# Node tiles of 125 nodes in 128 lanes, and windows of 128 edges for five destination nodes, in a graph layer with a mixture of experts

## The chip, the cores and the metric

The kernel runs on one core of one Trainium2 chip. The metric is the device time of one execution in microseconds (us).

## The reference

There are 3125 nodes with 256 features and 53,125 directed edges (`src`, `dst`), sorted by `dst`. Cut to what matters:

```python
# graph layer, on layernorm(x); edges get one more self loop per node
deg  = segment_sum(ones, src, N);  r = rsqrt(deg)
out  = segment_sum((r[src] * r[dst])[:, None] * (x @ W.T)[dst], src, N)
x    = x + out
# expert layer, on t = layernorm(x): eight experts, the two likeliest of each node
p    = softmax(t @ router_w.T);  rw, re = top_k(p, 2);  rw /= rw.sum()
y    = t + sum_e combine[:, e] * (gelu(t @ w1[e] + b1[e]) @ w2[e] + b2[e])
x    = x + y
```

## The kernel before, in words

Nodes lie in `NT` = 25 tiles `X[:, t, :]` of 128 lanes: node n is lane n % 128 of tile n // 128. The last tile holds 53 nodes, its other lanes are zeros (a GpSimd memset ahead of all loads, L569). `NP` = 3200 is the number of lanes.

**Start** (0 to 104 us of the span). SyncE loads the edges, the small weights and `X` (L472 to L484). VectorE forms for each edge the value `dst * NP + src` (L845 to L847), which SyncE writes to a table in DRAM (L489). The edges are cut into *windows*: window g takes the 128 edges from the first one whose destination is at least `GROUP * g`, with `GROUP` = 4 and `NG` = 25 * 32 = 800 windows. To find the starts, VectorE compares in `NH` = ceil(NG / 128) = 7 rounds (L864, L865), GpSimd gathers `NH` blocks of the table (L610), and VectorE scans, compares and sums them (L918 to L922); GpSimd gathers the windows (`NH` indirect DMAs, L617), and TensorE and VectorE work out how many rounds the main stage needs: as many as the fullest window has lots of 128 edges (L1344, L930 to L945). Around this VectorE builds one-hot rows of the sources (L894) whose products on TensorE (L1333) are the degrees. Then 25 tiles of features `H` are computed (L1355, L1365). ScalarE computes the layernorm sums from `X` meanwhile (L712 to L723) and waits for the degrees (L727).

**Window keys** (104 to 112 us). TensorE transposes the gathered windows (L1421, `NH` transposes), VectorE takes them apart into the low 7 bits (lane of the source) and a key (source tile and destination within the group), in passes over `NG` columns (L1016 to L1023).

**Main stage** (112 to 308 us). For each destination tile t, VectorE builds in two halves one-hot rows `hotlow` and `hotkey` of 16 windows each (`onehots`, L1034); TensorE multiplies the two per window, 128 by 100 columns (L1397, 32 windows per tile in 8 sets of 4, each set into one PSUM bank); ScalarE copies each set to `CNT` (L750); a DMA transpose on SyncE's queue turns `CNT` into `AT`, the counts of edges between tiles (L501; two buffers of `CNT`, so the copies of tile t wait for the transpose of tile t-2). From tile 6 on TensorE also does *aggregates*: `AT` times `H` in ten matmuls of 256 columns (L1379), five aggregates per tile step, one after every second set, and VectorE adds each to `X` (L1043). The order of these is written out by hand in `step` and in VectorE's loop.

**Routing** (308 to 405 us). In five chunks of five tiles: normalise (L1083), transpose and multiply with the router's weights, choose two experts (`pick`, L1104 to L1131), rank each node within its expert (`place`, L1136 to L1143), and ten indirect DMAs per chunk on GpSimd's queue send the rows to their experts' regions in DRAM (L676). `pick` and `place` are chains in which VectorE waits for each of its own instructions. For the last tile of the last chunk `live` and `dead` take the empty lanes out (L1121, L1138).

**Experts** (405 to 523 us): 56 tiles of 128 rows through two matmul layers (L1492, L1504); results go back to DRAM at row `2 * lane number + k` of `ybuf` (L685). **End** (523 to 556 us): SyncE loads `yplanes` in five chunks (L551), VectorE adds both planes to `X` (L1288, L1290), and SyncE writes `out` (L556 by chunk; the last tile, with 53 nodes, in two more DMAs, L558 and L559, of 48 rows and 5).

Of the kernel before, what the change touches and what calls it, by code (L numbers as in the profile page):

```python
# [19 lines left out]
ALU = mybir.AluOpType  # L20
# [6 lines left out]
def gnn_moe(nc, x, src, dst, W, router_w, w1, b1, w2, b2, out):  # L27
# [6 lines left out]
    FULL = N // P  # L34
    TAIL = N - FULL * P
    GROUP = 4
    GPT = P // GROUP
# [4 lines left out]
    SETW = 4  # L42
    SPT = GPT // SETW
    SD = SETW * GROUP
    STEP = 16
    STEPS = GPT // STEP
    SPS = STEP // SETW
# [16 lines left out]
    CONSTS = 14  # L64
    assert NT % BT == 0 and NB % 2 == 1 and EP >= E and KD == 2 and NT * P == NP

    ctx = ExitStack()
    with ctx:
        def sb(name, shape, dt):
            return ctx.enter_context(nc.sbuf_tensor(name, shape, dt))  # L70
# [47 lines left out]
        hotlow = arena[:, o:o + STEPS * STEP * P].rearrange("p (s w c) -> p s w c", s=STEPS, w=STEP)  # L118
        o += STEPS * STEP * P
# [78 lines left out]
        hotkey = late(P, [STEPS, STEP, COLS], F16)  # L198
# [74 lines left out]
        keytab = sb("keytab", [P, NT, GROUP], F16)  # L273
# [140 lines left out]
        ZEROS = NE + 1 + -(-2 * (NP - N) // P)  # L414
# [50 lines left out]
        def _(sp):  # L465
# [3 lines left out]
            sp.wait_ge(s_pad, 3)  # L469
# [9 lines left out]
            for a in range(0, FULL, 6):  # L479
                sp.dma_start(X[:, a:a + 6, :],  # L480
                             x[a * P:(a + 6) * P, :].rearrange("(t p) c -> p t c", p=P)).then_inc(s_x, 16)
            cut = TAIL // 16 * 16
            sp.dma_start(X[0:cut, FULL, :], x[FULL * P:FULL * P + cut, :]).then_inc(s_x, 16)
            sp.dma_start(X[cut:TAIL, FULL, :], x[FULL * P + cut:N, :]).then_inc(s_x, 16)  # L484
# [65 lines left out]
            for c in range(NB):  # L550
                sp.dma_start(yplanes[:, c * BT:(c + 1) * BT, :, :], planes[:, c * BT:(c + 1) * BT, :, :]).then_inc(s_planes[c], 16)  # L551
            for c in range(NB):
                sp.wait_ge(s_fin, (c + 1) * BT)
                n = BT if c < NB - 1 else BT - 1
                t = c * BT
                sp.dma_start(out[t * P:(t + n) * P, :].rearrange("(t p) c -> p t c", p=P),  # L556
                             X[:, t:t + n, :]).then_inc(s_out, 16)
# [978 lines left out]
```

## Time and profile before

| | |
|---|---|
| median of 3 runs | 557.83 us (557.57 to 558.0) |
| the profiled execution | 558.0 us, its span 556.1 us |
| mean granted TensorE clock | 0.818 of full |
| busy share: TensorE, VectorE, ScalarE, GpSimd | 70%, 74%, 44%, 31% |
| chain that ended last, by engine | TensorE 56%, VectorE 23%, DMA 6%, issue 6% |

The columns of rows 1 below end with the granted clock as a share of full, the mean busy share of 16 DMA engines, and GB/s. The span runs from the first to the last instruction or transfer; the time of an execution has 1.9 us more around it. Busy shares are means over stages with different limits, so they say little of what one stage is worth. "L" numbers are lines of the kernel before. PE is TensorE, DVE VectorE, ACT ScalarE, POOL GpSimd, SP SyncE; SPq is SyncE's issuing of DMAs. The chain that ended last is followed back from the last instruction, at each step to what released it.

### The profile page before, as it was taken

How to read it: one execution, taken by the hardware profiler on the slowest of the kernel's cores; microseconds unless marked ns; L12 is line 12 of the kernel's file. 1: busy time of each engine (PE TensorE's matmuls, PEld its weight loads, DVE VectorE, ACT ScalarE, POOL GpSimd, SP SyncE). 2: the span in 40 equal slices, each digit the busy share in tenths (PEclk: the TensorE clock that was granted, in tenths of full speed). 3: DMA queues.
4: the chain of work that ended last, by engine and by line, in shares of the span. 5: the costliest groups of instructions: out<-in, count | busy, mean ns of one | idle time of the engine just before them, and what ended most of it. 6: DMA issues, size and time to landing. Idle time of an engine off the chain costs nothing.

```text
span 556.1 us, 12450 instructions
## 1 busy us (share of the span) xinstructions
PE 390.3 (70%) x3866; PEld 328.8 (59%) x3866; DVE 413.2 (74%) x928; ACT 247.0 (44%) x627; POOL 173.1 (31%) x213
## 2 busy tenths in 40 slices
PE   2254999457899999999999655440049999999200
PEld 1153877345799999999988544440037777777100
DVE  3999966699799999999557888669954555455196
ACT  0791079348455555555300222471036676767100
POOL 4135036540000000000000105776707788555300
PEclk9999589756799999999999655555559999999755
DMA  6301000047776765746690301222537668775396
GB/s 205 101 22 31 1 1 0 11 102 166 119 162 93 151 122 95 146 96 144 119 302 3 96 1 67 107 99 84 183 58 121 135 144 152 146 137 101 121 392 215
DMA packets 141510, 63.26 MB, mean 114 GB/s; under 512 B 122426, under 2 KB 134400, under 8 KB 141324
## 3 DMA queue, kind: packets, MB, share of 16 engines
q1 hardware_dynamic: 131660, 48.33, 38.4%
q0 software_dynamic: 5760, 14.14, 8.0%
q10 hardware_dynamic: 4032, 0.03, 0.7%
q8 instruction: 34, 0.56, 0.4%
q14 instruction: 24, 0.20, 0.1%
HBM read 16.99 MB, written 18.76 MB: 64 GB/s over the span
## 4 chain that ended last, share of the span: by engine, by line
PE 56%; DVE 23%; DMA 6%; issue 6%; ACT 4%; POOL 2%; SPq 2%; POOLq 0%; ACTq 0%; DVEq 0%
PE bank L1379 25%; PE bank L1492 8%; PE bank L1504 7%; PE bank L1397 5%; PE bank L1365 4%; DMA arena<-arena 3%; PE bank L1333 3%; DVE X L1288 2%; DVE X L1290 2%; DVE second L894 2%; DVE emax L1156 2%; PE bank L1355 1%; POOL dispatched_rows L676 1%; PE bank L1437 1%; ACT arena L750 1%
## 5 line engine op out<-in xcount | busy, mean ns | idle before, releaser
L1379 PE MATMUL bank<-arena 128*128 128x256 f16 x1250 | 150.2, 274 | 1.5 <-DMA arena<-arena 1.5
L1379 PEld LDWEIGHTS bank<-arena 128*128 128x128 f16 x1250 | 118.7, 98 | 15.0 <-issue 1.8
L750 ACT ACTIVATE arena<-bank 128x400 f16<-128x400 f32 x200 | 88.3, 507 | 82.4 <-PE bank L1397 75.8
L1492 PE MATMUL bank<-arena 128*128 128x128 f16 x672 | 62.3, 230 | 27.2 <-DMA arena<-dispatched_rows 24.5
L1043 DVE SCALAR_TENSOR_TENSOR X<-bank,rsdown,X 128x256 f32<-128x256 f32 x125 | 58.1, 481 | 31.1 <-PE bank L1379 31.1
L1492 PEld LDWEIGHTS bank<-arena 128*128 x672 | 49.6, 100 | 40.0 <-issue 29.6
L685 POOL DMA_INDIRECT expert_rows<-arena x56 | 56.9, 1016 | 44.7 <-DVE arena L1269 33.7
L1397 PE MATMUL bank<-second,arena 128*128 128x100 f16 x800 | 58.0, 224 | 16.4 <-DVE second L1034 12.7
L1260 DVE SCALAR_TENSOR_TENSOR arena<-arena 128x256 f16<-128x256 f32 x56 | 27.7, 494 | 48.5 <-ACT arena L821 45.1
L676 POOL DMA_INDIRECT dispatched_rows<-arena x50 | 49.8, 995 | 43.9 <-DVE arena L1143 27.4
L1397 PEld LDWEIGHTS bank<-second,arena 128*128 128x128 f16 x800 | 50.2, 106 | 21.6 <-ACT arena L750 10.5
L1034 DVE TENSOR_TENSOR arena<-iotah,second 128x2048 f16<-128x2048 f16 x50 | 60.9, 1219 | 1.5 <-PE bank L1397 1.4
L638 POOL MEMSET done<- 1x1 f32 x1 | 0.1, 89 | 190.5 <-DVE X L1043 190.5
L816 ACT ACTIVATE arena<-bank,arena 128x128 f32<-128x128 f32 x112 | 45.1, 453 | 28.6 <-PE bank L1492 25.0
L1504 PE MATMUL bank<-arena 128*128 x336 | 48.5, 280 | 2.4 <-DVE arena L1260 1.8
L1034 DVE TENSOR_TENSOR second<-keytab,second 128x1600 f16<-128x1600 f16 x50 | 49.3, 985 | 0.0
L1504 PEld LDWEIGHTS bank<-arena 128*128 128x128 f16 x336 | 28.0, 98 | 14.7 <-issue 4.1
L1333 PE MATMUL bank<-second 128*64 128x50 f16 x416 | 24.7, 222 | 11.0 <-DVE second L894 10.4
L1333 PEld LDWEIGHTS bank<-second 128*64 128x64 f16 x416 | 22.1, 147 | 13.8 <-DVE second L894 13.5
L1269 DVE SCALAR_TENSOR_TENSOR arena<-bank,arena 128x256 f32<-128x256 f32 x56 | 26.8, 479 | 3.5 <-issue 2.9
L821 ACT ACTIVATE arena<-arena 128x256 f16<-128x256 f32 x56 | 28.4, 508 | 1.8
L894 DVE TENSOR_TENSOR second<-iotah,second 128x1024 f16<-128x1024 f16 (+1 forms) x52 | 28.7, 618 | 0.1
(275 smaller groups left out, 514.9 us busy)
## 6 DMA issues: line engine op xcount, KB each, us to landing
arena<-expert_rows SPq DMA_DIRECT2D x5, 1280.0 KB, 12.2
second<-in_L_ffn_w SPq DMA_DIRECT2D x16, 256.0 KB, 4.0
X<-in_x SPq DMA_DIRECT2D x4, 768.0 KB
out<-X SPq DMA_DIRECT2D x4, 640.0 KB
dispatched_rows<-arena SPq DMA_DIRECT2D x9, 130.0 KB
arena<-in_L_ffn_b SPq DMA_DIRECT2D x1, 1024.0 KB, 5.4
arena<-dispatched_rows SPq DMA_TRANSPOSE x56, 3.1
expert_rows<-arena POOLq DMA_INDIRECT x56, 3.1
```

What stands on the lines that cost most here:

```text
L676: pool.indirect_dma_start(xs, bass.IndirectOffsetOnAxis(posI[:, t, w:w + 1], 0), rows16[:, c % RB, q, :].bitcast(I32), None, bounds_check= ...
L685: pool.indirect_dma_start(ybuf, bass.IndirectOffsetOnAxis(idxI[:, j:j + 1], 0), ysb[:, j % YR, :], None, bounds_check=2 * NP - 1, oob_is_e ...
L750: act.activation(CNT[:, t % 2, :].rearrange("p (a d) -> p a d", a=NT)[:, :, g * SD:(g + 1) * SD], bank[g % CB][:, 0:NT * SD].rearrange("p ...
L816: act.activation(hidf[:, j % 2, f * P:(f + 1) * P], bank[j % HB][:, f * P:(f + 1) * P], ACT.Gelu, bias=b1t[:, f, j:j + 1], scale=tab[:, 0, ...
L894: last = dve.tensor_tensor(hot[:, b % DR, :, :].rearrange("p w (c b) -> p w c b", b=2), iotah[:, 0:c].rearrange("p (c b) -> p c b", b=2).u ...
L1034: last = dve.tensor_tensor(hot[:, s, :, :].rearrange("p w (c b) -> p w c b", b=2), table.rearrange("p (c b) -> p c b", b=2).unsqueeze(1).t ...
L1043: dve.scalar_tensor_tensor(X[:, a, :], half_slot(n), rsdown[:, a:a + 1], X[:, a, :], ALU.mult, ALU.add).then_inc(s_aa, 1)
L1333: last = mm(bank[7][0:DL, 0:DH], srclows[:, b % DR, c, :], srchighs[:, b % DR, c, :], start=False, stop=False)
L1379: last = mm(half_slot(n), AT[:, d % (2 * BT), c * BT + q, :], H[:, s, d, :], start=(j == 0 and s == 0), stop=(j == BT - 1 and s == 1))
L1397: last = mm(bank[g % CB][:, 0:NT * SD].rearrange("p (a d) -> p a d", a=NT)[:, :, w * GROUP:(w + 1) * GROUP], hotlow[:, g // SPS, g % SPS * ...
L1492: last = mm(bank[j % HB][:, f * P:(f + 1) * P], wparts[:, bass.ds(expert[j], 1), 0, sw, k * D + f * P:k * D + (f + 1) * P].rearrange("p e ...
L1504: last = mm(bank[3 + j % 4][:, 0:D], hid[:, j % HB, sh, k * P:(k + 1) * P], wparts[:, bass.ds(expert[j], 1), 1, sw, k * D:(k + 1) * D].rea ...
```

## The change

A tile holds `TN` = 125 nodes in lanes 0 to 124; lanes 125 to 127 of every tile are padding. A source's lane number becomes `src + 3 * (src // 125)`. A window serves five destination nodes: 25 windows per tile, 625 in all, `NH` = 5. The sets of a tile are of 4, 3, 3, 3, 3, 3, 3, 3 windows, its halves of 13 and 12; a key has 125 columns (`COLS`), and `hotkey` rows are padded to 126. Loads of `X` and `yplanes` and the stores of `out` go by five tiles in two DMAs, of 112 lanes and of 13. The zeros of the padding lanes of `X` come by one DMA of 3 lanes by 100 pieces of 256 bytes, after a wait for the constants, instead of the memset; those of `CNT` by a memset among the constants. `live` and `dead` are applied to all chunks. The two DMAs that cleared the unused end of `ybuf` go. The diff, cut:

```diff
-    GROUP = 4
-    GPT = P // GROUP
+    TN = N // NT
+    CUT = TN // 16 * 16
+    GROUP = 5
+    GPT = TN // GROUP
...
-    SETW = 4
-    SPT = GPT // SETW
-    STEP = 16
+    KEYS = COLS + COLS % 2
+    PER125 = 4195
+    SETS = (4, 3, 3, 3, 3, 3, 3, 3)
+    STEP = (sum(SETS[:SPS]), sum(SETS[SPS:]))
@@ sync
-            sp.wait_ge(s_pad, 3)
+            sp.wait_ge(s_pad, 2)
...
-            for a in range(0, FULL, 6):
-                sp.dma_start(X[:, a:a + 6, :], ...
-            sp.dma_start(X[0:cut, FULL, :], ...
-            sp.dma_start(X[cut:TAIL, FULL, :], ...
+            for a in range(0, NT, BT):
+                part = rows_of(x[a * TN:(a + BT) * TN, :])
+                sp.dma_start(X[0:CUT, a:a + BT, :], part[0:CUT]).then_inc(s_x, 16)
+                sp.dma_start(X[CUT:TN, a:a + BT, :], part[CUT:TN]).then_inc(s_x, 16)
+            sp.wait_ge(s_const, CONSTS)
+            sp.dma_start(X[TN:P, :, :].rearrange("p t (a c) -> p (t a) c", c=P // 2),
+                         zerosh[TN:P, :].bitcast(F32).unsqueeze(1).to_broadcast([P - TN, NT * D // (P // 2), P // 2])).then_inc(s_x, 16)
...
-            for a in range(2 * N, 2 * NP, P):
-                n = min(P, 2 * NP - a)
-                sp.dma_start(ybuf[a:a + n, :], zrow[0:n, 0:D].bitcast(F32)).then_inc(s_zero, 16)
...
-                sp.dma_start(yplanes[:, c * BT:(c + 1) * BT, :, :], planes[:, c * BT:(c + 1) * BT, :, :]).then_inc(s_planes[c], 16)
+                at = slice(c * BT, (c + 1) * BT)
+                sp.dma_start(yplanes[0:CUT, at, :, :], planes[0:CUT, at, :, :]).then_inc(s_planes[c], 16)
+                sp.dma_start(yplanes[CUT:TN, at, :, :], planes[CUT:TN, at, :, :]).then_inc(s_planes[c], 16)
...
+                sp.dma_start(part[0:CUT], X[0:CUT, t:t + BT, :]).then_inc(s_out, 16)
+                sp.dma_start(part[CUT:TN], X[CUT:TN, t:t + BT, :]).then_inc(s_out, 16)
-            sp.dma_start(out[FULL * P:FULL * P + cut, :], X[0:cut, FULL, :]).then_inc(s_out, 16)
-            sp.dma_start(out[FULL * P + cut:N, :], X[cut:TAIL, FULL, :]).then_inc(s_out, 16)
@@ gpsimd
-            pool.memset(X[:, FULL, :], 0.0).then_inc(s_pad, 1)
...
-            const(pool.tensor_copy(keytab[:], keytabf[:]))
+            const(pool.memset(keytab[:, COLS:KEYS], -5.0))
+            const(pool.tensor_copy(keytab[:, 0:COLS], keytabf[:].rearrange("p t g -> p (t g)")))
+            const(pool.memset(CNT.rearrange("p s (a d) -> p s a d", a=NT)[:, :, :, TN:P], 0.0))
@@ scalar
-                    act.activation(CNT[:, t % 2, :].rearrange("p (a d) -> p a d", a=NT)[:, :, g * SD:(g + 1) * SD],
-                                   bank[g % CB][:, 0:NT * SD].rearrange("p (a d) -> p a d", a=NT),
+                    first, sd = GROUP * sum(SETS[:g]), GROUP * SETS[g]
+                    act.activation(CNT[:, t % 2, :].rearrange("p (a d) -> p a d", a=NT)[:, :, first:first + sd],
+                                   bank[g % CB][:, 0:NT * sd].rearrange("p (a d) -> p a d", a=NT),
@@ vector
+            link(dve.tensor_scalar(esrc[:], fsrc[:], float(PER125), None, ALU.mult))
+            link(dve.tensor_scalar(esrc[:], esrc[:], 19, None, ALU.arith_shift_right))
+            link(dve.scalar_tensor_tensor(fsrc[:], esrc[:], float(P - TN), fsrc[:], ALU.mult, ALU.add))
             dve.scalar_tensor_tensor(eval_[:], fdst[:], float(NP), fsrc[:], ALU.mult, ALU.add).then_inc(s_val, 1)
...
-                    win = bass.ds(t * GPT + s * STEP, STEP)
+                    win = bass.ds(t * GPT + s * STEP[0], STEP[s])
...
-                if c == NB - 1:
-                    link(dve.tensor_scalar(picked[:, BT - 1, :], picked[:, BT - 1, :], live[:], None, ALU.mult))
+                link(dve.tensor_scalar(picked[:], picked[:], live[:], None, ALU.mult))
...
-                if c == NB - 1:
-                    link(dve.tensor_scalar(ranks[:, BT - 1, :], ranks[:, BT - 1, :], dead[:], None, ALU.add))
+                link(dve.tensor_scalar(ranks[:], ranks[:], dead[:], None, ALU.add))
@@ tensor
-                        for w in range(SETW):
+                        for w in range(SETS[g]):
...
-                                      hotlow[:, g // SPS, g % SPS * SETW + w, :], hotkey[:, g // SPS, g % SPS * SETW + w, :],
+                                      hotlow[:, s, first + w, :], hotkey[:, s, first + w, 0:COLS],
```

## Rows read from the trace of the kernel before

**Rows 1.** Windows view, five stretches: length, busy us of PE, PEld, DVE, ACT, POOL, clock, DMA.
```profile
104.20:111.70 7.50, 1.43 (x7) 0.97 (x7) 5.92 (x11) 0.00 (x0) 4.19 (x4) 0.54 0.11 28
111.70:142.10 30.40, 18.40 (x200) 14.89 (x200) 28.75 (x28) 19.92 (x48) 5.12 (x4) 0.56 0.69 149
...
146.70:272.50 125.80, 125.80 (x1501) 115.32 (x1498) 111.04 (x163) 65.70 (x147) 0.00 (x0) 1.00 0.64 119
...
336.90:404.60 67.70, 20.35 (x114) 19.48 (x112) 54.47 (x212) 22.27 (x55) 49.73 (x50) 0.50 0.31 112
...
529.00:552.10 23.10, 0.00 (x0) 0.00 (x0) 22.11 (x50) 0.00 (x0) 0.00 (x0) 0.50 0.89 331
```

**Rows 2.** Timeline, one tile step of the saturated stretch: start, length, engine, line.
```profile
241.55 0.52 PE L1397 MATMUL bank<-second,arena 128*128 128x100 f16 x8
...
241.92 1.25 PE L1379 MATMUL bank<-arena 128*128 128x256 f16 x10
...
243.01 0.52 PE L1397 MATMUL bank<-second,arena 128*128 128x100 f16 x8
```

**Rows 3.** Lines view, start: busy, mean ns, idle before and its releasers.
```profile
L610 POOL DMA_INDIRECT arena<-edge_table,cgI x7 | 7.9, 1128 | 13.2 <-DVE cgI L867 11.4 <-issue 1.8
L864 DVE TENSOR_SCALAR second<-bank,thr 128x416 f32<-128x416 f32 x7 | 4.6, 651 | 0.3
L865 DVE TENSOR_REDUCE cg<-second 128x1 f32<-128x416 f32 x7 | 4.1, 586 | 0.2
L847 DVE SCALAR_TENSOR_TENSOR second<-second 104x512 f32<-104x512 f32 x1 | 0.7, 693 | 0.0
L727 ACT ACTIVATE deg<-bank 64x25 f32<-64x25 f32 x2 | 0.4, 186 | 28.0 <-PE bank L1350 28.0
L882 DVE TENSOR_SCALAR second<-second 128x416 int32<-128x416 int32 x1 | 0.4, 376 | 0.0
L569 POOL MEMSET X<- 128x256 f32 x1 | 0.3, 320 | 0.1
```

**Rows 4.** Chain that ended last, 0 to 112 us: start, length, what.
```profile
37.93 2.33 DVE arena L918 x7
40.28 1.10 DVE arena L920
...
42.75 3.15 PE bank L1344 x14
...
47.59 0.57 issue
...
104.36 1.44 PE bank L1421 x7
...
108.02 1.00 DVE second L1020
```

**Rows 5.** Lines view, the one-hot rows of the main stage.
```profile
L1034 DVE TENSOR_TENSOR arena<-iotah,second 128x2048 f16<-128x2048 f16 x50 | 60.9, 1219 | 1.5 <-PE bank L1397 1.4
...
L1034 DVE TENSOR_TENSOR second<-keytab,second 128x1600 f16<-128x1600 f16 x50 | 49.3, 985 | 0.0
```

**Rows 6.** Chain that ended last, 112 to 145 us.
```profile
118.50 6.36 DMA arena<-arena
...
136.59 5.42 DMA arena<-arena
...
142.14 2.31 PE bank L1379 x10
```

**Rows 7.** Timeline, routing: GpSimd's longest wait, and the instruction `dead`.
```profile
378.82 0.97 POOL L676 DMA_INDIRECT dispatched_rows<-arena  x1 [2.78 <-DVE arena L1096]
...
388.10 0.23 DVE L1138 TENSOR_SCALAR arena<-arena 128x8 f32<-128x8 f32 x1
```

**Rows 8.** Timeline, the last two stores.
```profile
552.54 0.50 SPq L558 DMA_DIRECT2D out<-X  x1
553.09 0.92 SPq L559 DMA_DIRECT2D out<-X  x1
```

More of the change, by code:

```diff
@@ L41, in gnn_moe @@
     COLS = GROUP * NT
-    SETW = 4
-    SPT = GPT // SETW
-    SD = SETW * GROUP
-    STEP = 16
-    STEPS = GPT // STEP
-    SPS = STEP // SETW
+    KEYS = COLS + COLS % 2
+    PER125 = 4195
+    assert all(s * PER125 >> 19 == s // TN for s in range(NP)) and NP * PER125 < 1 << 24
+    SETS = (4, 3, 3, 3, 3, 3, 3, 3)
+    SPT = len(SETS)
+    STEPS = 2
+    SPS = SPT // STEPS
+    STEP = (sum(SETS[:SPS]), sum(SETS[SPS:]))
+    STEPW = max(STEP)
     NS = NT * SPT
@@ L63, in gnn_moe @@
     EPS = 1e-5
-    CONSTS = 14
-    assert NT % BT == 0 and NB % 2 == 1 and EP >= E and KD == 2 and NT * P == NP
+    CONSTS = 16
+    assert NT % BT == 0 and NB % 2 == 1 and EP >= E and KD == 2 and TN * NT == N and GPT * GROUP == TN == 125 and sum(SETS) == GPT
     ctx = ExitStack()
@@ L197, in gnn_moe @@
         hself = late(P, [5, D], F32)
-        hotkey = late(P, [STEPS, STEP, COLS], F16)
+        hotkey = late(P, [STEPS, STEPW, KEYS], F16)
         winI = late(P, [NG], I32)
@@ L1287, in _ @@
                     dve.wait_ge(s_xup, t + 1)
-                    link(dve.scalar_tensor_tensor(X[:, t, :], yplanes[:, t, 0, :], cw[:, t, 0:1], X[:, t, :],
-                                                  ALU.mult, ALU.add))
-                    dve.scalar_tensor_tensor(X[:, t, :], yplanes[:, t, 1, :], cw[:, t, 1:2], X[:, t, :],
-                                             ALU.mult, ALU.add).then_inc(s_fin, 1)
+                    for k in range(2):
+                        add = dve.scalar_tensor_tensor(X[0:TN, t, :], yplanes[0:TN, t, k, :], cw[0:TN, t, k:k + 1],
+                                                       X[0:TN, t, :], ALU.mult, ALU.add)
+                        if k == 0:
+                            link(add)
+                    add.then_inc(s_fin, 1)
         @block.tensor
@@ L1395, in step @@
                         pe.wait_ge(s_cc, r * NS + n)
-                        for w in range(SETW):
-                            last = mm(bank[g % CB][:, 0:NT * SD].rearrange("p (a d) -> p a d", a=NT)[:, :, w * GROUP:(w + 1) * GROUP],
-                                      hotlow[:, g // SPS, g % SPS * SETW + w, :], hotkey[:, g // SPS, g % SPS * SETW + w, :],
+                        s, first = g // SPS, sum(SETS[g // SPS * SPS:g])
+                        for w in range(SETS[g]):
+                            last = mm(bank[g % CB][:, 0:NT * GROUP * SETS[g]].rearrange("p (a d) -> p a d", a=NT)[:, :, w * GROUP:(w + 1) * GROUP],
+                                      hotlow[:, s, first + w, :], hotkey[:, s, first + w, 0:COLS],
                                       start=True, stop=True)
```

34 lines of the change are left out of this document (13 added, 21 removed).

## The prediction

> **What bounds the kernel now.** I cut the span where the page's slices change character and asked the windows view who is busy in each stretch. From 146.7 to 272.5 us TensorE is busy for all of 125.80 us at full clock, with VectorE at 111.04 and ScalarE at 65.70 [rows 1]: here only TensorE's own time counts. From 111.7 to 142.1 us VectorE is at 28.75 of 30.40 and the clock at 0.56 [rows 1], but the chain of waits runs through the DMA transposes of tiles 0, 2 and 4 with ScalarE's copies between them, up to the first aggregate at 142.14 [rows 6]. At the start the chain is VectorE nearly throughout [rows 4]. In the routing GpSimd's 50 indirect DMAs take 49.73 of 67.70 us [rows 1], one behind the other, and wait at length only for the fourth chunk, for VectorE [rows 7]. At the end VectorE is busy 22.11 of 23.10 us [rows 1].
>
> So 25 windows instead of 32 per tile are worth little where the multiplications are: 25 times 125 columns is 3125, where 32 times 100 is 3200. What shrinks is what goes by windows: VectorE's `hotlow` rows, and all that has `NG` columns or `NH` rounds.
>
> **Start.** The memset ahead of the edge loads goes: 0.32 us [rows 3], all on the path, since SyncE waits for it. Three instructions of 512 columns are added between the edges and `eval_`, on the path of everything: a scalar one of 416 columns took 0.38, so 0.45 twice for 512, and the third 0.69 like L847 [rows 3]; with 0.04 between links, **+1.7**. `NH` 7 to 5 takes away two pairs of 0.65 and 0.59 [rows 3], with the links **-2.6**. Two of seven scans of 2.33 go, -0.67 [rows 4]. One VectorE column costs 1.03 ns (800 in 0.99 us, 896 in 1.09 [rows 4], fixed part taken out by the difference); L920, L921 and L931 lose 256 columns each, L933 and L935 175, in all 1118, -1.15. Four of the fourteen passes of L1344 go, -0.9 on TensorE, of which VectorE waits only at the "issue" of 0.57 before its next one-hot row [rows 4]; I take -0.3, between 0 and -0.6. Together these last, **-2.1**.
>
> The loads of `X` and the DMA of the padding lie on SyncE's queue ahead of the edge table's store. I cost them at nothing. ScalarE, which needs `X`, later waits 28.0 us for the degrees [rows 3]: that covers any likely lateness of `X`. GpSimd's first gather, which needs the table, waited 11.4 us for `cgI` [rows 3], and two of seven gathers of 1.13 us go. The price if this cover is gone: each microsecond by which the table is late beyond it.
>
> **Window keys.** Two of seven transposes go, -0.41 [rows 4]. VectorE's 5.92 us [rows 1] are mostly passes over 800 columns, now 625; less a fixed 0.15 each (2048 in 1.219 and 1600 in 0.985 [rows 5] leave 0.15 at no columns) and with their overlap, -0.9. **-1.3.**
>
> **Main stage to the first aggregate.** The path is tile 0's one-hot rows, products and copies, then three transposes and two tiles' copies. By 0.522 ns a column [rows 5], a tile has 6350 columns instead of 7296: -0.49. TensorE and ScalarE carry 3125 columns per tile instead of 3200, at about 1 ns a column 0.08 for each of three tiles on the path, and the first tile's last set is of 3 windows: -0.3. The transposes move the same bytes. **-0.8.** After the first tile VectorE's saving lies beside the transposes (6.36 and 5.42 us [rows 6]) and is worth nothing.
>
> **Saturated stretch.** Eight set matmuls last from 241.55 to 241.92, 46 ns each; ten aggregates from there to 243.01, 109 ns each [rows 2]. The operation wanted, 125 columns, lies between 100 and 256. If a matmul cost what it does per column at 256, 53 ns, a tile took 1.33 us for 1.47; the other end is the 109 of a 256-column one. It is nearest to the 100-column row, so I interpolate: 56 ns, 25 of them 1.40 us, -0.07 per tile, and with 19 tiles beside aggregates **-1.3** (-2.7 at 53 ns). The set of four after which an aggregate starts only shifts work within the step.
>
> A page speaks against this. The Trainium skill, "TensorE: Matmul & The Clock Gate", section "Back-to-back issue gap", says that a stream in which each matmul brings its own weights sustains about 81 ns at 128 columns. This trace disagrees for 100 columns, with weights of their own, at 46 ns; by the page the 25 would take 2.03 us and the stretch 10 us more.
>
> **Routing.** `live` and `dead` are now chain links in all chunks and go over 40 columns: the present one takes 0.23, 0.26 to its successor [rows 7]; I take 0.24. GpSimd's last wait is for the fourth chunk [rows 7], behind which it runs without a wait of that size; the fourth chunk's positions lie behind four `pick` and `place`, eight new links: **+1.9**. They delay `normalise_chunk`, and through it TensorE and ScalarE, so nothing of it is covered; if ScalarE's copies ended last in a chunk, it would be 1 at least.
>
> **End.** One of three stores behind the last add goes; the last two took 0.50 and 0.92 to issue [rows 8]. The bytes behind the last add grow from 565 to 625 KB. **-0.4**, between 0 and -0.9. The adds themselves, the 56 expert tiles, their rows and their order stay. The two `ybuf` clears that go had no one waiting.
>
> **Sum.** -0.3 + 1.7 - 2.6 - 2.1 - 1.3 - 0.8 - 1.3 + 1.9 - 0.4 = -5.2. The profiled execution took 558.0, which is 0.2 above the median of the runs; from the median, 557.83 - 5.2 = 552.6.
>
> **Rivals.** *More is gained.* TensorE at 53 ns gives -1.4 more. The first transpose took 6.36 us where a later one took 5.42 [rows 6], while GpSimd, busy 5.12 us in this stretch [rows 1], still gathered windows beside it; with five gathers for seven, up to -1. Against it: a first one may be long for itself. 550.0 to 551; chance 0.17.
>
> *The table is late.* SyncE issues ten loads of `X` for six, then 300 pieces of 256 bytes on few DMA engines, then the table. If the first gather then waits 3 us more than its cover, most of what the rounds gave is lost: 555.5. For it: more pieces stand before the table. Against it: the 11.4 us [rows 3]. 0.12.
>
> *The strips of 13 lanes* (slower). If the DMA of 13 lanes ran on one engine, that engine would carry at the end 5 times 130 KB of planes and 65 KB of `out` beside its share of the rest (525 KB), 1500 KB in place of 600. In the last stretch 16 engines moved 331 GB/s at a share of 0.89 [rows 1], 23 GB/s for each: 65 us instead of 26, the end some 35 us later, about 587. It decides below four engines: on n engines the strips add 42/n us to the 23 of the rest, against 26 now, 2.5 of slack (0.11 of 23.1 us) and the 5.2 gained. For it: no row shows a strip of this kind. Against it: the loads of 48 and 5 rows of before hold no one up. 0.05. The Trainium skill, "DMA: Bandwidth & Descriptors", section "Why a DMA increments its semaphore by 16 and not by 1", has a transfer run on the largest number up to 16 that divides its outermost size: 13 here, each with the 40 pieces of before, and the sum unchanged. No row here shows it.
>
> *A set matmul costs more than its columns* (slower): it would decide from 67 ns, where 25 take 1.68 us and eat the other 3.9 us; at the 109 of the 256-column one, +24 us, 578. 0.03. A second round of windows would double the main stage; but the fullest five destinations of the reference's inputs have 114 edges, so it doesn't come.
>
> **The numbers.** The forecast, 551 to 555, has 0.61, and 0.02 is left for what I don't see. A measurement here can tell about 0.2%, 1.1 us, from no change. Faster than that 0.87; within it 0.05, from the late table at its worst; slower 0.08. The range runs from the gains at their bounds, 549.0, to the late table, 556.0.
>
> **What would show it.** The degrees' last product 3.3 us earlier; the first aggregate 5.4 earlier; the saturated stretch shorter by about 1.3, with 25 matmuls per tile of 56 ns; the last dispatch only 4.8 earlier than before; a first wait for planes as long as before. Wrong it would be if a wait for `edge_table` or for the strips appeared in the chain, or if ScalarE's copies of 15 and 20 columns per tile were slower than those of 16.

## The result, and the profile after

The changed kernel took **565.61 us** (median of 4 runs, 564.32 to 566.23) against 557.86 of the kernel before (4 runs, 557.57 to 558.0): ratio 1.0132, 95% interval 1.0115 to 1.0149. It is 1.3% slower; 552.6 was forecast, and 556.0 was the top of the range. The profiled execution has a span of 563.8 us, 7.7 more than before, at a mean granted clock of 0.829.

The sum below comes from cutting both spans at the same events. Last set is the end of the last set of products (taken at the start of the aggregate behind it), dispatch the start of an indirect DMA of the routing, return the start of the last row DMA of the experts.

| stretch | before | after | difference | forecast |
|---|---|---|---|---|
| start to first aggregate | 142.14 | 137.05 | -5.1 | -5.4 |
| first aggregate to last set | 130.3 | 134.6 | +4.3 | -1.3 |
| last set to last dispatch | 131.1 | 134.3 | +3.2 | +1.9 |
| last dispatch to last return | 117.2 | 117.1 | -0.1 | 0 |
| last return to end of span | 35.3 | 40.7 | +5.4 | -0.4 |

The windows view of the kernel after, with the counterparts of the last two of rows 1 (the second is cut at 559.50, where the adds end):

```profile
336.70:406.00 69.30, 20.32 (x114) 19.45 (x112) 55.96 (x216) 22.27 (x55) 48.78 (x50) 0.50 0.30 106
...
533.00:559.50 26.50, 0.00 (x0) 0.00 (x0) 22.47 (x50) 0.00 (x0) 0.00 (x0) 0.50 1.05 267
```

In the second row VectorE does the same 50 adds as before, in 22.47 us, but within 26.50 instead of 23.10, and the DMA engines are busier while they move less, 267 GB/s instead of 331. The chain that ended last, with the window keys, from the transposes of the windows to the first one-hot row of the main stage; then one group from the lines view, and its counterpart from the timeline of the kernel before:

```profile
101.39 1.31 PE bank L1429 x5
...
107.29 1.46 DVE second L1030
108.87 0.10 DVE arena L1041
```

```profile
L1029 DVE CAST second<-second 128x1250 f16<-128x1250 int32 x1 | 1.5, 1455 | 0.0
```

```profile
109.66 0.99 DVE L1022 CAST second<-second 128x1600 f16<-128x1600 int32 x1
```

**The window keys did not shrink**: 7.5 us from 101.39 to 108.87, where it was 7.3 from 104.36 [rows 4] to 111.70 [rows 1]. Two casts that write each window's value twice take 1.46 and 1.45 us for 1250 columns, where they took 0.99 each for 1600. From there to the first aggregate it is 28.2 us instead of 30.4. Most of that lies in the first DMA transpose; ScalarE, in the timelines of before and after, resumes when it has landed:

```profile
124.95 6.64 ACT L750 ACTIVATE arena<-bank 128x400 f16<-128x400 f32 x16 [2.64 <-DMA arena<-arena]
```

```profile
120.27 3.32 ACT L754 ACTIVATE arena<-bank 128x500 f16<-128x500 f32 x8 [1.57 <-DMA arena<-arena]
```

That is 6.4 us after the transpose's start at 118.50 [rows 6] before, and 5.0 after its start at 115.25 now.

The timeline of the saturated stretch, the counterpart of rows 2:

```profile
237.88 0.65 PE L1405 MATMUL bank<-second,arena 128*128 128x125 f16 x7
238.36 1.26 PE L1386 MATMUL bank<-arena 128*128 128x256 f16 x10
239.46 0.58 PE L1405 MATMUL bank<-second,arena 128*128 128x125 f16 x6
239.87 1.26 PE L1386 MATMUL bank<-arena 128*128 128x256 f16 x10
```

Start to next start, six set matmuls take 0.41 us and seven 0.48: **69 ns each, where eight took 0.37, 46 each** [rows 2]. Ten aggregates still take 1.10, 110 ns each. A tile's set matmuls went from 32 times 46 ns, 1.47 us, to 25 times 69, 1.73; the tile step from 6.90 to 7.19 us. So 22% fewer matmuls cost 18% more.

The start, in GpSimd's part of the timeline; the bracket is the idle time before and what ended it:

```profile
25.10 1.14 POOL L613 DMA_INDIRECT arena<-edge_table,cgI  x1 [10.82 <-DMA edge_table<-padrow]
...
30.62 2.81 POOL L613 DMA_INDIRECT arena<-edge_table,cgI  x1 [0.31 <-issue]
```

The first gather now waits for the edge table and no longer for its indices, and the last takes 2.81 us where the others take 0.94 to 1.26. SyncE's queue in the timeline shows why the table is late:

```profile
13.01 0.95 SPq L488 DMA_DIRECT2D X<-zerosh  x1
14.09 5.12 SPq L494 DMA_DIRECT2D edge_table<-second  x1
```

The table's store held the queue for 5.12 us; before it started at 12.80 and took 0.31. The chain that ended last has both in it, the transfer of the table's second part and the last gather:

```profile
19.26 4.98 DMA edge_table<-padrow
30.62 6.96 DMA arena<-edge_table,cgI
```

And the end, from the timeline of all engines:

```profile
529.02 4.71 SPq L555 DMA_DIRECT2D arena<-expert_rows  x1
533.07 4.67 DVE L1294 SCALAR_TENSOR_TENSOR X<-arena,X 125x256 f32<-125x256 f32 x10 [12.11 <-DMA arena<-expert_rows]
...
538.48 4.67 DVE L1294 SCALAR_TENSOR_TENSOR X<-arena,X 125x256 f32<-125x256 f32 x10 [0.74 <-DMA arena<-expert_rows]
...
554.79 4.67 DVE L1294 SCALAR_TENSOR_TENSOR X<-arena,X 125x256 f32<-125x256 f32 x10 [0.49 <-DMA arena<-expert_rows]
```

Before every chunk of five tiles VectorE now waits for planes: 12.11 us for the first (10.40 before) and 0.49 to 0.99 for each later one, 3.04 for the four; the chunks come 5.2 to 5.7 us apart, and its own work on one is 4.67. Before, it was busy 22.11 of 23.10 us [rows 1].

### The profile page after: what moved, and what is told of

It is laid out like the page before. It is cut to its first block, busy times and chain, and to the rows that moved or that the text cites. A ratio compares the mean times of both kernels' runs of the same rounds, so it can differ in the third digit from the quotient of the medians.

```text
span 563.8 us, 12099 instructions
## 1 busy us (share of the span) xinstructions
PE 393.6 (70%) x3685; PEld 330.6 (59%) x3685; DVE 404.7 (72%) x933; ACT 248.7 (44%) x627; POOL 170.0 (30%) x208
## 4 chain that ended last, share of the span: by engine, by line
PE 52%; DVE 16%; DMA 9%; issue 7%; SPq 6%; ACT 5%; POOL 3%; ACTq 0%; POOLq 0%; DVEq 0%
PE bank L1386 24%; PE bank L1500 8%; PE bank L1405 7%; PE bank L1512 6%; DMA arena<-expert_rows 4%; PE bank L1340 3%; DMA arena<-arena 2%; PE bank L1372 2%; DVE emax L1161 2%; POOL dispatched_rows L679 1%; PE bank L1445 1%; DMA arena<-edge_table,cgI 1%; SPq L555 1%; ACT second L745 1%; DVE second L901 1%
## 5 line engine op out<-in xcount | busy, mean ns | idle before, releaser
L1386 PEld LDWEIGHTS bank<-arena 128*128 128x128 f16 x1250 | 121.3, 100 | 13.4 <-issue 0.6
L754 ACT ACTIVATE arena<-bank 128x500 f16<-128x500 f32 (+1 forms) x200 | 89.8, 520 | 83.1 <-PE bank L1405 78.2
L1050 DVE SCALAR_TENSOR_TENSOR X<-bank,rsdown,X 128x256 f32<-128x256 f32 x125 | 59.3, 481 | 41.3 <-PE bank L1386 41.3
L1405 PE MATMUL bank<-second,arena 128*128 128x125 f16 x625 | 63.8, 257 | 14.8 <-DVE second L1041 10.3
L820 ACT ACTIVATE arena<-bank,arena 128x128 f32<-128x128 f32 x112 | 45.1, 453 | 28.5 <-PE bank L1500 25.2
L1041 DVE TENSOR_TENSOR arena<-iotah,second 128x1664 f16<-128x1664 f16 (+1 forms) x50 | 49.5, 991 | 3.2 <-PE bank L1405 3.1
L1041 DVE TENSOR_TENSOR second<-keytab,second 128x1638 f16<-128x1638 f16 (+1 forms) x50 | 48.6, 971 | 0.0
L1512 PEld LDWEIGHTS bank<-arena 128*128 128x128 f16 x336 | 27.5, 97 | 14.7 <-issue 4.7
L1294 DVE SCALAR_TENSOR_TENSOR X<-arena,X 125x256 f32<-125x256 f32 x50 | 22.5, 483 | 16.0 <-DMA arena<-expert_rows 15.1
```

The source lines that it names most:

```text
L754: act.activation(CNT[:, t % 2, :].rearrange("p (a d) -> p a d", a=NT)[:, :, first:first + sd], bank[g % CB][:, 0:NT * sd].rearrange("p (a ...
L820: act.activation(hidf[:, j % 2, f * P:(f + 1) * P], bank[j % HB][:, f * P:(f + 1) * P], ACT.Gelu, bias=b1t[:, f, j:j + 1], scale=tab[:, 0, ...
L1041: last = dve.tensor_tensor(hot[:, s, 0:STEP[s], :].rearrange("p w (c b) -> p w c b", b=2), table.rearrange("p (c b) -> p c b", b=2).unsque ...
L1050: dve.scalar_tensor_tensor(X[:, a, :], half_slot(n), rsdown[:, a:a + 1], X[:, a, :], ALU.mult, ALU.add).then_inc(s_aa, 1)
L1386: last = mm(half_slot(n), AT[:, d % (2 * BT), c * BT + q, :], H[:, s, d, :], start=(j == 0 and s == 0), stop=(j == BT - 1 and s == 1))
L1405: last = mm(bank[g % CB][:, 0:NT * GROUP * SETS[g]].rearrange("p (a d) -> p a d", a=NT)[:, :, w * GROUP:(w + 1) * GROUP], hotlow[:, s, fir ...
```

## The experiments

Three losses had to be explained: the set matmuls, the end, the routing; the start is looked at behind them. Variants of the kernel after are compared with the kernel before on the same chip (there 558.56, 558.68 and 559.23 us in three groups of runs). The start varies between executions: in the kernel after and the next three variants, whose start is the same up to a DMA that no one waits for, the first aggregate came at 137.05, 137.81, 138.17 and 138.76 us. So a stretch is compared with the same stretch, not with its place in the span.

### What a set matmul costs

Four theories: this number of columns is just dear (N); the distance between rows of `hotkey` (126) matters (A); the 25 pieces of five columns in which a product is laid into its PSUM bank do (W); or it is something that lies beside the matmul in the kernel, and not its form (L). The first run measures the forms alone, 96 matmuls of each with weights of their own, between series of 30 matmuls of 256 columns.

> Leaves out all of the reference's work and writes rows of x as output; it only issues series of 96 matmuls, each with its own 128x128 weights, between series of 256-column ones, at full clock. In the changed kernel a 125-column matmul takes 68 to 70 ns, in the one before a 100-column matmul 46. Theory W (writes to PSUM in runs of 5 columns with gaps are what costs): the form 125 columns, runs of 5, takes 68 to 70 whatever the stride of the moving rows, the form with 125 contiguous PSUM columns 54 to 56, and 120 columns in runs of 5 about 65. Theory A (the moving rows begin at odd multiples of 4 bytes, 252 bytes apart): 68 to 70 for stride 126 in either PSUM form, 54 to 56 for stride 128 in either. Theory L (neither; what the load of weights leaves over, or what lies beside it in the kernel): all forms of 125 columns at 54 to 56 here. Theory N (the step lies at the number of columns itself): all forms of 125 and 124 columns at 68 to 70.

Measured at TensorE's full clock (1.00 granted in both runs of forms), as the distance from one series to the next over 96. The timeline of TensorE, with the series of 125 columns in pieces of five and the same flat, that is, in one piece:

```profile
48.99 6.92 PE L59 MATMUL bank<-moving,weights 128*128 128x125 f16 x96
55.74 3.46 PE L43 MATMUL bank<-wide,weights 128*128 128x256 f16 x30
59.03 5.62 PE L66 MATMUL bank<-moving,weights 128*128 128x125 f16 x96
64.49 3.44 PE L43 MATMUL bank<-wide,weights 128*128 128x256 f16 x30
```

125 columns in pieces of five: (55.74 - 48.99) / 96 = 70.3 ns. The same, flat: 56.9, and 55.0 at a distance of 128. At a distance of 128 the pieces of five stay at 70.3. 120 columns in pieces of five: 67.8. 100 columns in pieces of four and flat: 45.0 and 45.1; 128 in pieces of four and flat: 55.8 both. The distance of 126 costs 1.9 ns where the product is flat, and nothing where it is in pieces. So W holds, N, A and L fall as the cause of the 69 ns, and the pieces cost only where they are of five. In the kernel that is tried by two edits. The first lays each product into the bank in one piece and lets ScalarE's copy put the columns in order:

```diff
-  mm(bank[g % CB][:, 0:NT * GROUP * SETS[g]].rearrange("p (a d) -> p a d", a=NT)[:, :, w * GROUP:(w + 1) * GROUP],
+  mm(bank[g % CB][:, w * COLS:(w + 1) * COLS],
...
-  act.activation(CNT[:, t % 2, :].rearrange("p (a d) -> p a d", a=NT)[:, :, first:first + sd],
-                 bank[g % CB][:, 0:NT * sd].rearrange("p (a d) -> p a d", a=NT),
+  act.activation(CNT[:, t % 2, :].rearrange("p (a d) -> p a d", a=NT)[:, :, first:first + sd].rearrange("p a (w d) -> p a w d", d=GROUP),
+                 bank[g % CB][:, 0:NT * sd].rearrange("p (w a d) -> p a w d", a=NT, d=GROUP),
```

> The changed kernel, but each window's product goes to 125 contiguous PSUM columns and ScalarE puts the order right when it copies. Theory W: six set matmuls take 0.33 us instead of 0.41, a tile step 6.83 us instead of 7.17, the stretch of 19 such steps 6 us less, the time 559 to 560, unless ScalarE's copies get slower by more than the 3 us per tile step that it has spare. Theories A, L and N: set matmuls as in the changed kernel, 565.6 within 1 us.

**559.89 us, ratio 1.0024 (1.0011 to 1.0038)**: 0.0108 less than the change, about 6 us, and 0.0085 less than the next kernel, on the same chip, 4.7 us. The timeline of TensorE:

```profile
237.03 0.50 PE L1405 MATMUL bank<-second,arena 128*128 128x125 f16 x6
237.37 1.25 PE L1386 MATMUL bank<-arena 128*128 128x256 f16 x10
238.46 0.50 PE L1405 MATMUL bank<-second,arena 128*128 128x125 f16 x6
```

Six in 0.34 us, 57 ns each. First aggregate to last set took 129.0 us, against 130.3 before and 134.6 to 135.5 in the runs with pieces. ScalarE's copies did not get dearer (510 ns for a set of three windows and 587 for one of four, in both). The second edit keeps the pieces and sets the rows of `hotkey` 128 apart:

```diff
-  hotkey = late(P, [STEPS, STEPW, KEYS], F16)
+  hotkey = late(P, [STEPS, STEPW, P], F16)[:, :, :, 0:KEYS]
```

> The changed kernel with the rows of hotkey 128 columns (256 bytes) apart instead of 126, and nothing else. Theory A: set matmuls at 55 ns, tile step 6.83 us, time 559 to 560. Theories W, L and N: no change, 565.6 within 1 us.

565.13 us, 1.0109 (1.0092 to 1.0127), set matmuls unchanged: theory A falls. What it is in the pieces was asked in a second run of forms, all at a distance of 128:

> Leaves out all of the reference's work, as mm_forms did; series of 96 matmuls at full clock, all with moving rows 256 bytes apart, which differ in the number of columns and in the length of the runs in which they go to PSUM. Known from mm_forms: 100 columns 45 ns in runs of 4 and contiguous, 128 columns 56 in both, 125 columns 55 contiguous and 70 in runs of 5, 120 columns in runs of 5 68. Theory Q (PSUM takes writes in aligned quads of columns, so a run that isn't a whole number of quads costs extra): 100 columns in runs of 5, about 59, in runs of 10 about 50, in runs of 20 and 4 45; 120 columns in runs of 3 and 6 over 60, in runs of 4 and 8 53; single columns of 128 by far the slowest; runs of 25 and 7 a little over the contiguous. Theory R (each new run costs about 1.5 cycles whatever its length): 100 columns in runs of 5 45 plus 12, but then runs of 4 should have cost 15 more and did not, so only if it begins above 4. Theory O (only odd lengths cost): runs of 5, 3, 7, 25 and 1 slow, runs of 6, 10 and 2 at the contiguous 45 and 53.

The timeline of TensorE, with 100 columns in pieces of five and of twenty, 120 in pieces of three, 128 in single columns:

```profile
49.64 5.64 PE L59 MATMUL bank<-moving,weights 128*128 128x100 f16 x96
55.10 3.46 PE L43 MATMUL bank<-wide,weights 128*128 128x256 f16 x30
...
73.42 4.40 PE L83 MATMUL bank<-moving,weights 128*128 128x100 f16 x96
77.66 3.44 PE L43 MATMUL bank<-wide,weights 128*128 128x256 f16 x30
80.94 6.88 PE L91 MATMUL bank<-moving,weights 128*128 128x120 f16 x96
87.64 3.45 PE L43 MATMUL bank<-wide,weights 128*128 128x256 f16 x30
...
115.88 10.64 PE L123 MATMUL bank<-moving,weights 128*128 128x128 f16 x96
126.32 3.48 PE L43 MATMUL bank<-wide,weights 128*128 128x256 f16 x30
```

| columns | length of a piece | ns a matmul |
|---|---|---|
| 100 | 2, 4, 10 or 20 | 44.2 |
| 100 | 5 | 56.9 |
| 120 | 4, 6 or 8 | 52.5 |
| 120 | 3 | 69.8 |
| 126 | 7 | 66.5 |
| 125 | 25 | 57.9 |
| 128 | 1 | 108.8 |

Every even length is free, down to two columns; every odd one costs, and it costs by the piece: 12.7 ns for 20 pieces of five and 15.3 for 25 (70.3 against 55.0, from the first run), 2.9 for 5 of 25, 0.6 ns each; 17.3 for 40 pieces of three and 53.0 for 128 single columns, 0.4 each. Of the theories written ahead of it, only that of odd lengths holds. The Trainium skill, "Advanced Engine Details and Errata", section "PSUM Cachelines", asks that every two consecutive elements be contiguous, since two fp32 values share a line; these runs agree, with 44.2 against 56.9 ns. The same section's harder sentence, that any pattern that isn't contiguous slows matmuls, they don't bear out: 44.2 ns in pieces of two.

### The end: loads of 112 lanes and 13

The theory: the two-part loads are slower than one of 128 lanes. The rival: what is left behind the last add. The edit loads all 128 lanes, and one DMA clears the padding rows of `ybuf`:

```diff
-  sp.dma_start(yplanes[0:CUT, at, :, :], planes[0:CUT, at, :, :]).then_inc(s_planes[c], 16)
-  sp.dma_start(yplanes[CUT:TN, at, :, :], planes[CUT:TN, at, :, :]).then_inc(s_planes[c], 16)
+  sp.dma_start(yplanes[:, at, :, :], planes[:, at, :, :]).then_inc(s_planes[c], 16)
...
+  sp.dma_start(ybuf.rearrange("(t r) d -> t r d", t=NT)[:, 2 * TN:2 * P, :],
+               zrow[0:NT, 0:D].bitcast(F32).unsqueeze(1).to_broadcast([NT, 2 * (P - TN), D])).then_inc(s_zero, 16)
```

> The changed kernel with the planes loaded as before, all 128 lanes in one DMA per chunk (and one DMA more that clears the rows of the padding lanes in ybuf, early). Theory S (strips of 13 lanes: few SBUF ports or DMA engines for the bytes of the strip, so that the queue is held up by each): the first chunk lands 6.1 us after its issue as before instead of 7.9, the chunks follow VectorE at 4.6 us instead of 5.4, and the last stretch is 4 to 5 us shorter, 561; the strips of out are still there and may keep 1 us. Theory D (the last stretch is short of DMA throughput because 7 lanes per engine use it worse, not because of strips in the loads): 1 to 2 us less at most, 564.

**561.69 us, 1.0055 (1.0038 to 1.0072)**, 0.0054 or 3.0 us less than the kernel with `hotkey` rows 128 apart on the same chip. The timeline of its end:

```profile
526.76 7.89 SPq L556 DMA_DIRECT2D arena<-expert_rows  x5
532.80 23.01 DVE L1295 SCALAR_TENSOR_TENSOR X<-arena,X 125x256 f32<-125x256 f32 x50 [10.29 <-DMA arena<-expert_rows]
```

The first chunk lands 6.0 us after its issue (7.9 after the change), the 50 adds run without one wait, and last return to end is 35.6 us, as before (35.3). In the six profiles of kernels that load in two parts it is 39.3 to 40.7, and 39.3 in the one that the 3.0 us are measured against: the edit is worth 3.8 to 5.1 us of this stretch, and the total is nearer to the lower end. The stores of `out` still go as 112 and 13 lanes, and cost at most 0.3 us beside the adds. The forms of DMA alone, each awaited before the next:

> Leaves out all of the reference's work. Single DMAs, one after the other, each twice and each awaited: loads of planes by 5 tiles of 2 KB per lane, and stores of 1 KB per lane, for 128, 112, 125 and 120 lanes, for strips of 13 lanes at lane 112, at 64 and at 0, of 16 and 8 lanes at 112, and 112 and 13 together. Theory S (a strip of 13 lanes is slow for its bytes): the strip of 130 KB takes over half of the time over the fixed part that the 1120 KB of 112 lanes take. Ports (the strip's lanes are next to each other, and it is the SBUF side that is narrow): strips of 13 at any lane take the same, 16 lanes about 16/13 of it. Engines (few DMA engines carry the strip): 13 lanes take longer than 16 lanes, and 125 lanes several times longer than 128. If strips take only the fixed part of a DMA (about 2 us), Theory S falls, and the loss lies in what follows them in the queues.

SyncE's queue in the timeline; issue to next issue is what each took. Loads of 2 KB times 5 a lane: the second of two of 128 lanes (L31, to L33) and of 112 (L35, to L37), the first of 13 lanes (L37, to L39) and the first of 125 (L49, to L51):

```profile
7.67 0.40 SPq L31 DMA_DIRECT2D tile<-in_L_ffn_w  x1
13.37 0.34 SPq L33 DMA_DIRECT2D tile<-in_L_ffn_w  x1
19.73 0.33 SPq L35 DMA_DIRECT2D tile<-in_L_ffn_w  x1
26.03 0.36 SPq L37 DMA_DIRECT2D tile<-in_L_ffn_w  x1
28.95 0.31 SPq L39 DMA_DIRECT2D tile<-in_L_ffn_w  x1
...
43.65 0.27 SPq L49 DMA_DIRECT2D tile<-in_L_ffn_w  x1
55.69 0.27 SPq L51 DMA_DIRECT2D tile<-in_L_ffn_w  x1
```

| lanes | load, us | store of half the bytes, us |
|---|---|---|
| 128 | 5.7 | 3.3 |
| 120 | 8.2 | 4.1 |
| 112 | 6.3 | 3.6 |
| 125 | 12.1 | 6.8 |
| 112 and 13 | 7.5 to 7.8 | 3.9 |
| 16 | 2.95 | 2.1 |
| 13 | 2.9 | 2.0 |

Alone, the strip of 13 lanes is no slower than 16 lanes, 2.9 us, at lane 0, 64 or 112 alike, and a DMA of 8 lanes takes 2.8: the theory that a strip is slow for its bytes, as written ahead of this run, falls. **But the two parts together are slow, 7.5 to 7.8 us for fewer bytes than take 5.7, and both have a share in it**: the 112 lanes take 6.3 us for seven eighths of the bytes, 0.6 more than all, and the strip behind them adds 1.2 to 1.5. How much of the loss in the kernel is either's, or comes from ten loads in the queue instead of five, stays open, since the edit takes all of it away at once. A single DMA of 125 lanes takes twice the time. The Trainium skill, "DMA: Bandwidth & Descriptors", section "Why a DMA increments its semaphore by 16 and not by 1", puts a transfer on the largest number of engines up to 16 that divides its lanes: 5 for 125, which these 12.1 us fit in kind. But it gives 16 for 112 and 15 for 120, and neither 6.3 nor 8.2 us follows from that.

### The routing: two more links in four chunks

The kernel before, with `picked` times one and `ranks` plus zero in the chunks that had no such link:

```diff
+                else:
+                    link(dve.tensor_scalar(picked[:], picked[:], all_live[:], None, ALU.mult))
...
+                else:
+                    link(dve.tensor_scalar(ranks[:], ranks[:], none_dead[:], None, ALU.add))
```

> The kernel before, with the two links live and dead added to all chunks with values that change nothing (factor 1, summand 0, over 40 columns), and two small instructions ahead of the first chunk. In the changed kernel the way from the first dispatch to the last grew by 2.6 us and the first dispatch came 0.56 later relative to its stretch. Theory K (the links alone do it): eight links of 0.28 and two small ones of 0.2, the first to the last dispatch 2 to 2.6 us longer, the time 2.4 to 3.2 us over the kernel before, ratio 1.005. Rival (the excess over 1.9 comes from padding lanes or from other parts of the change): 1.5 to 2 us.

562.1 us, **1.0065 (1.0043 to 1.0087)**: 3.4 to 3.6 us, for eight links and for two small instructions ahead of the first chunk that make the one and the zero. By these the first dispatch comes 1.0 us later behind the last set, where the change made it 0.6. Its windows view from the first dispatch to the last, and under it GpSimd's wait for the fourth chunk in its timeline:

```profile
337.60:407.00 69.40, 20.43 (x114) 19.56 (x112) 56.04 (x217) 22.29 (x55) 48.83 (x50) 0.50 0.31 108
```

```profile
382.24 0.97 POOL L678 DMA_INDIRECT dispatched_rows<-arena  x1 [3.77 <-DVE arena L1098]
```

69.4 us as after the change (69.3), against 66.7 before, and the wait is 3.77 (after the change 3.76, before 2.78 [rows 7]). The links alone account for all that the routing lost. Between the dispatches the loss shows as two of GpSimd's waits, this one and the one for the third chunk, in the timelines of before and after:

```profile
363.45 0.97 POOL L676 DMA_INDIRECT dispatched_rows<-arena  x1 [0.83 <-DVE arena L1143]
```

```profile
364.88 0.97 POOL L679 DMA_INDIRECT dispatched_rows<-arena  x1 [2.43 <-DVE arena L1148]
...
381.22 0.97 POOL L679 DMA_INDIRECT dispatched_rows<-arena  x1 [3.76 <-DVE arena L1103]
```

They grew by 1.60 and 0.98 us. The converse takes them out of the kernel after, and masks the padding lanes once, by zero rows in the constants:

```diff
-  link(dve.tensor_scalar(picked[:], picked[:], live[:], None, ALU.mult))
...
-  link(dve.tensor_scalar(ranks[:], ranks[:], dead[:], None, ALU.add))
...
...
+  mask(pool.tensor_scalar(tri[:], tri[:], live[:], None, ALU.mult))
+  mask(pool.tensor_scalar(ones16[:], ones16[:], live[:], None, ALU.mult))
+  mask(pool.tensor_scalar(eoff[:], eoff[:], dead[:], None, ALU.add))
```

> The changed kernel without the links live and dead: since all tiles now end at lane 125, the rows of tri and ones16 of the padding lanes are set to 0 and their eoff to a million once, by five small GpSimd instructions beside VectorE's start of the routing. b_links showed that the links alone cost 3.4 us in the kernel before. Theory K: from the first to the last dispatch 66.4 us or less instead of 69.3, two links less before the first, time 3.2 to 3.9 us less, 561.8. Rival (in the changed kernel something else holds the routing up): under 1.5 us less.

562.76 us, 1.0074 (1.0049 to 1.0099), first to last dispatch 66.8 us: the time of before is back there. The same edit is the only difference between the last two kernels below, which lie 3.6 us apart.

### The start: a late table and a gather of 113 windows

First, the table's stores on SyncE's queue ahead of the loads of `X`:

```diff
+            sp.dma_start(tab[0:EP].rearrange("(p c) -> p c", c=EQ * P), eval_[:]).then_inc(s_table, 16)
+            sp.dma_start(tab[EP:TAB].rearrange("(p c) -> p c", p=1), padrow[:]).then_inc(s_table, 16)
             rows_of = lambda a: a.rearrange("(t p) c -> p t c", p=TN)
             for a in range(0, NT, BT):
...
-            sp.dma_start(tab[0:EP].rearrange("(p c) -> p c", c=EQ * P), eval_[:]).then_inc(s_table, 16)
-            sp.dma_start(tab[EP:TAB].rearrange("(p c) -> p c", p=1), padrow[:]).then_inc(s_table, 16)
```

> The changed kernel with the edge table's two stores ahead of the ten loads of X and the padding DMA on SyncE's queue. In the changed kernel GpSimd's first gather waited for the table until 25.10 us, 2.9 us after cgI, and VectorE for the last gather's landing at 37.58. Theory T (the table's lateness held up the start): the first gather at 23.0, VectorE doesn't wait before its scans, the first feature product 1.2 us earlier, the time 1 to 1.3 us less, 564.4. Rival (something else paces the start, such as the degrees' products or ScalarE, which now gets X later): under 0.3 us.

563.19 us, 1.0092 (1.0063 to 1.0122). In its GpSimd timeline the first gather waits for `cgI` again and starts 1.8 us earlier:

```profile
23.27 1.14 POOL L612 DMA_INDIRECT arena<-edge_table,cgI  x1 [8.98 <-DVE cgI L873]
```

VectorE's scans come 1.0 us earlier (36.66 for 37.68). Second, the last gather of each kind takes 128 windows instead of the 113 that are left:

```diff
-                n = min(P, NG - h * P)
+                n = P
```

> The changed kernel, but the last of the five gathers of table blocks and of windows takes all 128 lanes, as the other four do, instead of the 113 that 625 windows leave (the kernel before had 32 there). In the changed kernel that last gather occupies GpSimd for 2.81 us and lands 7 us after its issue; other gathers take about 1 us. Theory G (113 lanes, a prime number, is what makes it slow): the last gather takes about 1 us and lands within 3 us, VectorE doesn't wait before its scans, and the time is 1 to 1.5 us less, 564.2. Rival (the loads of X in the queues hold it up): as before this edit, 565.3 within 0.5.

564.42 us, 1.0093 (1.0066 to 1.0120). GpSimd's timeline:

```profile
30.58 1.39 POOL L613 DMA_INDIRECT arena<-edge_table,cgI  x1 [0.30 <-issue]
```

1.39 us instead of 2.81, and the scans at 36.8, 0.9 us earlier; the last gather of windows at the start takes 0.94 instead of 2.36. The times of these two runs aren't distinguishable from those of the other runs with this start; only the stretch shows the gain. Each edit alone ends the same wait of the scans (0.86 us before them), so they don't add up there.

### All of them

Pieces, planes, table and gather together, and then the masks as well:

> The changed kernel with contiguous PSUM columns, planes in DMAs of 128 lanes, the edge table's stores first and gathers of 128 lanes, but with the links. If the parts add up: 5.7 + 3.9 + 2.1 + 0.5 us less than the changed kernel, 553.3; if the table and the gather stand for the same wait and the rest is independent, 554.

554.73 us, 0.9923 (0.9897 to 0.9948), 0.7 to 1.4 us over what had been added up.

> The same with the masks in the tables instead of the links. If the parts add up, 3.4 us less than that, 550; that would be 1.5% under the kernel before. What is left of the change's own price then is the stores of out in two DMAs, some 0.3 us.

**551.12 us, 0.9869 (0.9846 to 0.9891)**: 1.3% under the kernel before, and again 1.1 us over what was expected. Its windows view, first aggregate to last set, first dispatch to last, and last return to end:

```profile
136.10:264.70 128.60, 128.60 (x1397) 117.57 (x1398) 105.19 (x166) 68.94 (x150) 0.00 (x0) 0.99 0.57 123
...
328.90:395.70 66.80, 20.43 (x114) 19.55 (x112) 53.81 (x210) 22.27 (x55) 48.88 (x49) 0.50 0.31 110
513.20:548.70 35.50, 0.00 (x0) 0.00 (x0) 22.11 (x50) 0.00 (x0) 0.94 (x1) 0.50 0.78 275
```

## Why the prediction was wrong, point by point

**Two steps failed, of about the same size**: the price of the set matmul (5.6 us, -1.3 forecast and +4.3 measured) and the end, where I left the loads in two parts at nothing (5.8 us, -0.4 and +5.4). Either alone takes the time out of the range. The routing adds 1.3. The start came out within 0.3 of its sum, but by errors that cancel.

**The set matmul.** I took 56 ns, by interpolation between 46 at 100 columns and 109 at 256. As a price per column that is right: flat, 125 columns take 55.0 to 56.9, and the stretch then comes out 1.3 us shorter than before (129.0 against 130.3), the very term of the sum; that it agrees to the tenth is luck, since the stretch varies by 0.9 us between profiles of the same work. But the change also altered the length of the pieces in which a product is written, from four to five, and I compared rows by their number of columns alone, a row's label being `128x100` whatever its pattern in PSUM. Odd pieces made it 69: +4.3 instead of -1.3 us. The rival of this name had decided from 67 ns, with a chance of 0.03; it came, by a cause that I had not named. The 81 ns at 128 columns that the Trainium skill gives in "TensorE: Matmul & The Clock Gate", section "Back-to-back issue gap", isn't what happened: 55.8 with weights of their own.

**The end.** I costed the loads at nothing changed: -0.4, measured +5.4 us. The rival of the strips decided only if fewer than four engines carried one; the runs show a strip that alone takes no longer than 16 lanes, a part of 112 lanes that is slower than one of 128, and 7.5 to 7.8 us for both against 5.7. I read a slack of 2.5 us from a busy share of 0.89 [rows 1], which counts busy engines and not how fast a chunk comes: after the change the share was higher, 1.05, for fewer GB/s. The adds use up a chunk in 4.67 us, and the loads bring one every 5.2 to 5.7, and that shows as the five waits, 4.7 us longer together. With loads of 128 lanes the stretch is 35.6 us.

**Routing.** The mechanism was right and the term too small: I looked at GpSimd's wait for the fourth chunk alone, and that for the third, 0.83 us before, grew more. +1.9 was forecast, +3.2 measured. A `live` link takes 0.24 to 0.30 us and 0.28 to 0.33 to its successor, not 0.24, since it covers 40 columns and not 8; eight of them are 2.4. The remaining 0.8 was not traced to an instruction.

**Start.** The late table came, as I had it as a rival with 3 us and 0.12: the first gather left its cover by 1.8 us. SyncE's queue took 5.12 us for the issue of one store, which stands behind ten loads and the DMA of the padding; I had costed the loads ahead of it at nothing, against 11.4 us that GpSimd waited, although that wait was for `cgI` and said nothing of when the table came. The gather of 113 windows has its part in this: VectorE's scans waited 0.86 us for the last gather, and either edit alone takes that wait away. So the degrees' last product came 2.2 us earlier, not 3.3.

**To the first aggregate.** The -5.1 near the -5.4 of the sum is luck, in three parts. The 25 tiles of features, costed at nothing, took 0.7 us less (70.91 to 104.36 before, 68.68 to 101.39 after), at a granted clock of 1.00 instead of 0.93 between 70 and 99 us; in the variants it was 0.92 to 1.00, and they took 32.7 to 34.3. The window keys took 0.1 us more and not 1.3 less: I had VectorE's cost per column unchanged, and the two casts took 0.46 us more each instead of 0.2 less. In all eight variants of the kernel after they take the same; what of it is the odd number of windows, 625 for 800, or another thing about these arrays, no run tries. And from there to the first aggregate it was 2.3 us less and not 0.8, 1.4 of it in the first transpose: half of the rival *more is gained*, with its chance of 0.17, came too. That transpose is as short in all eight variants (4.9 to 5.0 us), and why isn't shown. With 137.8 to 138.8 in the first three variants the total is nearer to -4 than to -5.4.

**What held.** The aggregates (35.1 us for the rest after the last set in both), the experts and the adds themselves did not move. ScalarE's copies of 15 and 20 columns per tile took 510 and 587 ns, where those of 16 took 507, and in the saturated stretch they held no one up.

**What the edits give back.** Between the kernel after and the last one of all edits, first aggregate to last set went from 134.6 to 128.7 us, last set to last dispatch from 134.3 to 131.0, the end from 40.7 to 35.5, the start from 137.05 to 136.07, and the experts took 0.3 more: the 15.1 between the two spans. Each of the three losses is accounted for by the edit that undoes its cause; the loss in the window keys is still there. What is left under the kernel before is about 7 us (1.3%), a little more than the 5.2 forecast.

## What to carry to other kernels

When a change alters a size, look at what patterns it alters with it: a group of five turned runs of four fp32 columns in PSUM into runs of five, 128 lanes into 112 and 13, and 800 windows into 625, and the first two together cost more than the whole saving. Keep runs in PSUM even, and load all 128 lanes here even where some are padding; mask padding in constants that are read once rather than by links in a chain. A wait says nothing of how early the things are that did not end it.

## What the runs showed of the hardware that I had not expected

- A matmul that writes its columns into PSUM in runs of odd length is slower, 56.9 ns for 44.2 at 100 columns in runs of five, 108.8 for 55.8 at 128 in single columns; runs of 2, 4, 6, 8, 10 and 20 cost nothing.
- A load of 112 lanes takes 6.3 us and one of 120 lanes 8.2, where 128 lanes take 5.7 for more bytes; one of 125 takes 12.1. A strip of 13 lanes takes 2.9 alone, and 1.2 to 1.5 more behind the 112. Why stays open. Only the time of each form was measured, not the load on each engine or port.
- An indirect gather of 113 rows takes 2.81 us, one of 128 rows in its place 1.39; for the windows 2.36 and 0.94.
- A store behind ten loads and the DMA of the padding held SyncE's queue for 5.12 us, and 0.31 behind six loads.
- A VectorE cast of 1250 columns (625 windows twice) takes 1.46 us, one of 1600 (800 windows twice) 0.99.

Open as well are the 0.8 us of the routing that its eight links don't explain by their own time, and what made the first transpose 1.4 us shorter.
